# A perceiver with two mixtures on one core: router results made late, logits and splits in the normalisations, value product in the attention's loop

## What was changed

1. **Boundaries ahead of a mixture.** Eight row buffers instead of four, four PSUM banks instead of two, `turned` one stage later. PE makes the logits there (`logits`, as the boundary's `project`). The early casts run there too: ACT's from stage 5, DVE's from stage 6; three instead of five in the second mixture.
2. **Router.** A class `Late` takes out three pieces: `weigh` (the weights), `experts` (the list) and `destinations`. DVE runs them in the tiles' block. In the first mixture: `experts` ahead of the first split, the other two between the first and the second. In the second: `experts` at tile 2, `destinations` at tile 13, `weigh` at tile 14, each ahead of the tile's result. Fourteen casts instead of twelve lie in tiles 0 to 11. `k.m_known` counts what is known: PE, ACT and DVE wait for 2 (experts) ahead of their first read, POOL waits for 3 (destinations) ahead of the first scatter, behind the first gathers. One product and one reduction serve all choices where there were one each per choice.
3. **Single attention.** The value product of a tile, the addition to the tokens and the statistics join the loop. The boundary behind it has no `produce` and no statistics, takes all roots at once (`root_all`, `invert_all`), and norms.

The diff, cut to its core:

```diff
@@ boundary @@
-    PB, TB = 0, 2
+    PB, TB, AHEAD = (0, 0, 4) if b.rows else (0, 2, 2)
+    RB = 8 if b.rows else 4
...
-                if 0 < s <= H:
+                if b.rows and 1 < s <= H + 1:
+                    turned(2 * s - 4)
+                    turned(2 * s - 3)
+                if not b.rows and 0 < s <= H:
                     turned(2 * s - 2)
                     turned(2 * s - 1)
+                if b.slots and 5 <= s < 5 + b.slots.mix.early:
+                    b.slots.cast_high(act, s - 5)
...
             for s in range(H + 1):
+                if b.mean:
+                    if s == 0:
+                        invert_all()
+                    else:
+                        norm(2 * s - 2)
+                        norm(2 * s - 1)
...
+                if b.slots and 6 <= s < 6 + b.slots.mix.early:
+                    b.slots.cast_low(dve, s - 6)
+            if b.slots:
+                for i in range(H - 5, b.slots.mix.early):
+                    b.slots.cast_low(dve, i)
@@ mixtures @@
-MIX1 = Mixture(1, E1, K1, 1, 2 * C * I1 + 2 * D, P, 5, (3, 5, 11, 17), 1.0)
+MIX1 = Mixture(1, E1, K1, 1, 2 * C * I1 + 2 * D, P, 3, (3, 5, 11, 17), 1.0)
+def logits(k, mix, wg):
+    def project(pe, g, part):
+        if part == 0:
+            for t in range(4 * g, 4 * g + 4):
+                products = [(w, x, c) for w, x in three(wg, (k.n_h, k.n_l)) for c in range(C)]
+                for n, (w, x, c) in enumerate(products):
+                    last = pe.matmul(k.ps[:, 7, t * mix.E:(t + 1) * mix.E], x[:, c, t * P:(t + 1) * P], w[:, c, :], start=(n == 0), stop=(n == len(products) - 1))
+            if g == G - 1:
+                last.then_inc(k.m_logits.sem, 1)
@@ first_tiles, DVE @@
+            late.experts(dve, r)
             split(0)
+            late.destinations(dve, r)
+            late.weigh(dve)
             split(1)
@@ second_tiles @@
-            return range(mix.early + u, mix.early + u + 1) if mix.early + u < mix.count else ()
+            rest, tiles = mix.count - mix.early, NT - 4
+            return range(mix.early + rest * u // tiles, mix.early + rest * (u + 1) // tiles) if u < tiles else ()
...
+                if u == 2:
+                    late.experts(dve, r)
+                if u == NT - 3:
+                    late.destinations(dve, r)
+                if u == NT - 2:
+                    late.weigh(dve)
                 result(u)
...
+                if s == 0:
+                    pool.wait_ge(k.m_known.sem, k.m_known.at(3))
                 scatter(s)
@@ single_attention @@
+                def values(n):
+                    pe.wait_ge(k.b_taken.sem, k.b_taken.at(n + 1))
+                    for c in range(C):
+                        last = pe.matmul(ps[:, TB + (n + 1) % 2, D:2 * D], o_t[n % 2][:, c, :], wv[:, c, :], start=(c == 0), stop=(c == C - 1))
+                    last.then_inc(k.b_valued.sem, 1)
...
+                    if n > 1:
+                        turn_outputs(n - 2)
                     if n < NQ:
                         turn(n)
                     if 0 < n <= NQ:
                         weigh(n - 1)
                     if n > 1:
-                        turn_outputs(n - 2)
+                        values(n - 2)
...
                     if n + 2 < NQ:
                         maximum(n + 2)
+                    if n > 2:
+                        add(n - 3)
+                    if n > 3:
+                        stats(n - 4)
+                    if n > 4:
+                        vary(n - 5)
                     if n < NQ:
                         turned(n)
```

322 lines of the change are left out of this document (195 added, 127 removed).

## The program it belongs to

```python
# layer 0's mixture (left), layer 1's (right)
vals, idx = top_k(softmax(x @ Wg), 2)          scores = sigmoid(x @ gate_w.T); sb = scores + gate_bias
w = vals / (sum(vals) + 1e-9)                  # the 2 best of 4 groups by their 2 best sb
y = silu(x @ W1[e] + b1[e]) @ W2[e] + b2[e]    idx = top_k(masked sb, 4); w = scores[idx] / sum * 2.5
out = sum_k w_k y_k + 0.1 * shared(x)          out = sum_k w_k (silu(x @ w1[e]) * (x @ w3[e])) @ w2[e] + shared(x)

# layer 1's cross attention, one head
q, k, v = query @ wq + bq, key @ wk + bk, value @ wv + bv
out = softmax(q @ k.T / 16) @ v
```

## Baseline

| what | value |
|---|---|
| time, median of 3 runs (lowest to highest) | 1519.88 us (1517.51 to 1522.65) |
| the profiled execution | 1531.23 us, span 1529.2 us |
| busy, share of the span: PE, DVE, ACT, POOL | 77%, 67%, 54%, 28% |
| mean granted clock of PE | 0.874 |
| moved by transfers | 151.45 MB, mean 99 GB/s |

### One profiled run, no edit

One profiled execution on the slowest core, in us unless ns is written; L12 is line 12 of the kernel. 1 busy time (PEld: TensorE's weight loads), 2 busy tenths in 40 slices (PEclk: granted clock), 3 DMA queues, 4 the chain that ended last, 5 costly groups with the idle time before them and its releaser, 6 DMA issues. The chain is left out here.

```text
span 1529.2 us, 41178 instructions
## 1 busy us (share of the span) xinstructions
PE 1169.9 (77%) x13430; PEld 862.1 (56%) x13430; DVE 1031.0 (67%) x2885; ACT 826.0 (54%) x2163; POOL 435.7 (28%) x480
## 2 busy tenths in 40 slices
PE   4899999998798539999999927678723327787890
PEld 2688888886344429988888724235611215555660
DVE  5699999997647777966666545345779228454566
ACT  6688888885588546844444306127454125444450
POOL 0555555551200000023333202000200641555550
PEclk9999999999899759999999958789955659899895
DMA  2333333331000283011111169970160320222228
GB/s 95 99 78 80 82 76 81 81 82 64 1 1 1 91 318 155 2 57 47 51 50 51 37 204 321 348 234 1 66 255 28 87 65 19 73 76 78 78 69 281
DMA packets 111934, 151.45 MB, mean 99 GB/s; under 512 B 13632, under 2 KB 96960, under 8 KB 111680
## 3 DMA queue, kind: packets, MB, share of 16 engines
q1 hardware_dynamic: 95792, 114.11, 23.6%
q0 software_dynamic: 11328, 30.95, 6.6%
q10 hardware_dynamic: 4688, 4.72, 0.9%
HBM read 127.97 MB, written 21.76 MB: 98 GB/s over the span
## 5 line engine op out<-in xcount | busy, mean ns | idle before, releaser
L1291 ACT ACTIVATE mixture_and_attentions_h<-ps,mixture_and_attentions_b 128x128 f32<-128x128 f32 x440 | 125.3, 373 | 137.3 <-PE ps L1243 134.3
L1243 PE MATMUL ps<-xture_and_attentions_m_w 128*128 128x128 f16 x1872 | 156.2, 219 | 1.8 <-DVE xture_and_attentions_m_w L1319 1.7
L1243 PEld LDWEIGHTS ps<-xture_and_attentions_m_w 128*128 x1872 | 129.1, 98 | 37.1 <-issue 3.5
L648 POOL TENSOR_TENSOR ads_and_recurrence_ctx_s<-ads_and_recurrence_ctx_c,ads_and_recurrence_ctx_s 128x512 f16<-128x512 f32 x64 | 74.2, 1159 | 178.2 <-ACT ads_and_recurrence_ctx_s L577 178.2
L597 ACT ACTIVATE ads_and_recurrence_probs<-ps,s_and_recurrence_neg_max 128x257 f32<-128x257 f32 x256 | 117.7, 480 | 1.1 <-DVE s_and_recurrence_neg_max L679 1.1
L1261 PE MATMUL ps<-xture_and_attentions_m_w,ixture_and_attentions_hs 128*128 x312 | 117.5, 379 | 1.0 <-DVE xture_and_attentions_m_w L1344 1.0
L1599 POOL DMA_INDIRECT tage_second_mixture_rows<-n_rows,e_second_mixture_r_token x79 | 76.8, 973 | 133.7 <-POOLq L1002 110.0
L1475 PE MATMUL ps<-stage_second_mixture_m_w,stage_second_mixture_x_s 128*128 x474 | 98.5, 348 | 20.7 <-ACT stage_second_mixture_x_s L1517 13.9
L1603 POOL DMA_INDIRECT y_rows<-stage_second_mixture_y,ge_second_mixture_r_dest x79 | 77.1, 976 | 124.6 <-DVE stage_second_mixture_y L1571 114.5
L1371 POOL DMA_INDIRECT ture_and_attentions_rows<-n_rows,e_and_attentions_r_token x39 | 39.0, 999 | 258.1 <-POOLq L1002 159.6
L1327 DVE TENSOR_SCALAR ixture_and_attentions_hs<-mixture_and_attentions_h 128x512 f16<-128x512 f32 x110 | 47.6, 433 | 87.7 <-PE ps L1262 71.3
(11 more groups left out here) (401 smaller groups left out, 3371.9 us busy)
## 6 DMA issues: line engine op xcount, KB each, us to landing
ads_and_recurrence_ctx_t<-in_ctx_t SPq DMA_DIRECT2D x64, 257.0 KB, 2.7
e_and_attentions_b_ctx_t<-in_ctx_t SPq DMA_DIRECT2D x15, 1028.0 KB, 9.1
ure_and_attentions_b_ctx<-in_ctx SPq DMA_DIRECT2D x30, 512.0 KB, 8.9
xture_and_attentions_m_w<-in_m_w SPq DMA_DIRECT2D x2, 5632.0 KB, 37.3
ds_and_recurrence_mask_i<-in_mask SPq DMA_DIRECT2D x256, 32.1 KB, 1.7
tage_second_mixture_rows<-y_rows SPq DMA_DIRECT2D x16, 512.0 KB, 9.6
stage_second_mixture_m_w<-in_m_w SPq DMA_DIRECT2D x2, 3840.0 KB, 20.5
xture_and_attentions_m_w<-in_m_w SPq DMA_DIRECT2D x1, 5120.0 KB, 16.6
```

What stands on the lines that cost most here:

```text
L1243: last = pe.matmul(ps[:, UB + 2 * (u % 2) + f // PER, (f % PER) * P:(f % PER + 1) * P], slots.of(e, c, at, P), a[:, c, :], start=(n == 0), ...
L1291: last = act.activation(h32[n][:, at:at + P], ps[:, UB + 2 * (u % 2) + n, at:at + P], ACT.Silu, scale=1 / (WS * NS), bias=b1[:, bass.ds(e ...
```

## Timing with the edit

Faster: a run takes 1.7% less time than it did.

The changed kernel took 1496.87 us (median of 4 runs, 1495.91 to 1502.37), the kernel before beside it 1520.70 us (4 runs, 1517.51 to 1522.65): a ratio of 0.9834, 95% interval 0.9804 to 0.9865, **23.8 us less**. Forecast were 26.2 us less and 1494. Comparisons leave out an execution that lies over 1.5% above the fastest of its kernel; that matters for two of the experiments only (three of six executions of `weigh_early`, two of six of the last kernel), and for these the medians given are over all six.

The account below looks back on a forecast made before the run. No one engine bounds the kernel: DVE the routers, PE the first tiles, transfers the single attention's loop. Terms 1.3 - 11.5 + 0 - 3.0 - 22.0 + 9.0 = -26.2 us, from median 1519.88 to 1494, range 1480 to 1508.

Parts of the forecast that it names:

- terms 1 and 4: The mixtures' boundaries, +1.3 us, and the single attention with the boundary behind it, -3.0 us.
- term 6: Second mixture's tiles, +9.0 us: experts +1.2, two more casts +2.9, destinations +0.3, weights +4.6; bounds 0 and 15.5.
- Boundaries, +1.3: Both mixtures' boundaries: +0.7 and +0.6 us, early casts added, ACT's wait for the first row store removed.
- Router 1, -11.5: First mixture's router: casts -5.3 us, weights -2.8, experts' list -2.3, joined product 0.2 and destinations 0.9 saved.
- First tiles, 0: First mixture's tiles: no change, experts (2.3 us) run in DVE's 4.30 us wait; bounds 0 and 4.3.
- Single attention and its boundary, -3.0: Late products and last tile's work +5.8 us; the boundary behind gives back -4.1 and -4.7.
- The cover by transfers: Single attention's loop: sixteen value products, 15.2 us, fit under the 22.6 us in which PE has nothing to do.
- Router 2, -22.0: Second mixture's router: start to scores -9.5 us, weights -5.3, experts' list -4.5, joined products and reductions -1.0, tail -1.7.
- The rule: Second mixture's gathers: by the skill's rule all 4.6 us of the experts' list would lengthen them; forecast took 0.35 per DVE instruction.
- my 0.7: Second mixture's gathers: the experts' list adds two long DVE instructions at 0.35 us each, 0.7 us.
- The slower rival: Gathers' stretch: DVE's longer program brings one more PE stop of 30.86 us, total +4.7, 1524.6 us; chance 0.04.

Follow-up runs that it names:

- weigh_early: Changed kernel with the second mixture's weights at tile 1 instead of tile 14: 1501.09 us, ratio 0.9742 to the kernel before; repeated, 1494.27 us, ratio 0.9806.
- the last kernel: Changed kernel with both the weigh_early and the other_bank edits: 1486.98 us, ratio 0.9777 to the kernel before.
- other_bank: Changed kernel with the single attention's value product in the other of two memory banks shared with the transposes: 1496.80 us, ratio 0.9821 to the kernel before.
- change_again: The changed kernel measured once more with no edit: 1502.22 us, ratio 0.9812 to the kernel before.
- late_off: Changed kernel with weights, experts' list and destinations back in the routers of both mixtures: 1516.16 us, ratio 0.9922 to the kernel before.

## Review

### Why the prediction was right, point by point

The total was right: 26.2 us less forecast, 23.8, 29.1 and 21.8 measured. Routers and first tiles carry it by the mechanism forecast (-33.5 counted, -33.3 in the profile of after). That it came so close is in part luck: terms 1 and 4 missed by -2.0 and +2.9 and nearly cancel, and term 6 can't be told to better than the 7.7 us by which its stage varies. By its terms:

1. **Boundaries, +1.3: -0.7 measured, out of two wrong sizes.** The casts cost 3.7 and 3.4 us, not 2.2 and 2.4: DVE had little time to spare even after the last row. The rest of the boundaries' change gave 4.0 and 3.8, not 1.5 and 1.8; I had priced it by the one wait in the earlier trace rows and left out ACT's eight waits for PE's transposes (5.0 us), which are gone too. How much is the ring's and how much the later `turned`'s isn't shown.
2. **Router 1, -11.5: -11.9.** Late work 6.5 of it (5.1 + 0.9 counted), casts 5.5 (5.3).
3. **First tiles, 0: +0.4, -0.7, +0.8 in three profiles.** Experts hid in the wait for the first tile as said: it fell from 4.30 us to 1.37.
4. **Single attention and its boundary, -3.0: -0.1.** The failed step is "five products (4.7) and the last tile's addition and statistics (1.0) come behind it: +5.8". From the last scores to the block's end it was 8.8 us before and 16.4 after, +7.6. What was missing are three stops for DVE's addition, 0.60 + 0.46 + 0.46 = 1.5 us; I had priced PE's added work and not the order that a shared bank puts on it. Without the stops (`other_bank`'s edit, in the last kernel's profile at full clock) the tail fell by 1.6 to 2.5. The boundary gave back 8.5 as forecast (8.8), its first projection came 11.0 us behind its start (11.3), and the loop up to the last scores took 70.1 us (69.3 before; no longer than before in the two other profiles). The forecast had no term for the boundary's clock, which fell to 0.86. Two slips in its sum don't matter: 4.7 and 1.0 make 5.7, and a quarter of 15.4 is 3.9. The cover by transfers held, as these two rows of PE's groups show, before and in `change_again`: the wait for context halves, and the loop doesn't get longer for it. But PE still waits for context before six to eight of the sixteen tiles (nine before), not before most.

```profile
L1883 PE MATMUL ps<-e_and_attentions_b_ctx_t,ture_and_attentions_qp_t 128*32 128x257 f32 x256 | 20.6, 453 | 20.7 <-DMA e_and_attentions_b_ctx_t<-in_ctx_t 19.9 <-PEq L175 0.8
```

```profile
L1973 PE MATMUL ps<-e_and_attentions_b_ctx_t,ture_and_attentions_qp_t 128*32 128x257 f32 x256 | 18.5, 415 | 10.1 <-DMA e_and_attentions_b_ctx_t<-in_ctx_t 9.3 <-PEq L177 0.8
```

5. **Router 2, -22.0: -21.8.** The piece up to the scores fell from 11.3 to 1.8 us, the -9.5 counted. Late work is 11.1 (5.3 + 4.5 + 1.7 = 11.5 counted).
6. **Second tiles, +9.0: +4.4, +8.5, +0.8.** By its rows: experts 0 instead of 1.2, destinations 0 instead of 0.3, casts some +2 (the stretch that DVE bounds is 29.7 for 28.0) instead of 2.9, weights 4.0 instead of 4.6. That makes some 6, which lies within these three. `late_off`, which has the casts but not the late pieces, lies within them too (+4.6), so the sum of the stage doesn't confirm the price of any of them.

**The rule.** I had read a price of 0.35 us per DVE instruction out of a gather that took 1.29, and set it against the Trainium skill, "SBUF — State Buffer", section "SBUF: two separate sides", by which POOL's descriptor writing stands still for the whole of certain DVE instructions. The reading was wrong: that gather began 1.02 us into a cast of 1.48, so only 0.46 us of them lay side by side. Where a gather lies beside a whole cast, it is later by nearly all of it. From the last kernel, POOL and DVE:

```profile
1191.50 2.26 POOL L1682 DMA_INDIRECT tage_second_mixture_rows<-n_rows,e_second_mixture_r_token  x1 [0.30 <-issue]
```

```profile
1191.46 1.48 DVE L997 SCALAR_TENSOR_TENSOR stage_second_mixture_m_w<-stage_second_mixture_m_w 128x1280 f16<-128x1280 f32 x1
```

That is 1.32 us over 0.94, where 1.44 of the cast was left: for the casts the trace agrees with the Trainium skill. For the experts' list it agrees in part. In `change_again` the list ran beside the gathers. The gather that began inside its comparison (L1068) was late by 1.16 us, with 1.28 of it left; the next one began inside its reduction (L1070) and was late by 0.02:

```profile
1198.69 2.10 POOL L1682 DMA_INDIRECT tage_second_mixture_rows<-n_rows,e_second_mixture_r_token  x1 [0.30 <-issue]
1201.10 0.96 POOL L1682 DMA_INDIRECT tage_second_mixture_rows<-n_rows,e_second_mixture_r_token  x1 [0.30 <-issue]
```

```profile
1198.57 1.41 DVE L1068 TENSOR_TENSOR stage_second_mixture_y<-stage_second_mixture_y,consts_sb 128x1264 f32<-128x1264 f32 x1
1200.02 1.47 DVE L1070 TENSOR_REDUCE stage_second_mixture_y<-stage_second_mixture_y 128x79 f32<-128x1264 f32 x1
```

Over the twelve profiles with 44 gathers, eight gathers began inside the comparison. They were late by 0.30 to 1.16 us, each by 0.12 or 0.13 less than was left of it. Seven began inside the reduction and took 0.94 to 0.96. So of the list's 4.6 us only the comparison's 1.41 counts, as far as a gather begins in it: less than the 4.6 of the rule at its worst, and my 0.7 lay in between for a wrong reason. In the profile of after the list ran behind the last gather, and the question had no weight.

**The slower rival** did not come. Its premise, that the long stop is no fixed thing, held the other way round: it can be missing.
